# Attention keys spread over partitions by four strided transfers, with channels interleaved by head

## The edit

The weights' columns of the queries and keys, and their biases, are put in another order of channels: within each 32, first all four heads' channel 0, then channel 1, and so on. So the channels of head n (mod 4) stand on every fourth partition, and four transfers, each over 32 partitions with a step of 4, spread all 16 heads. The weights are loaded raw into `wraw`, and GpSimd copies them into the new order once, in the second iteration; the biases are reordered on VectorE and transposed on TensorE. Beside that, ScalarE writes `y2T` ahead of the window keys, TensorE transposes `y2T` one step earlier, VectorE takes `stats` of x1 ahead of a softmax sum and the last window shift behind the addition that makes x4, and `keep_busy` has 2 matmuls for 5 in one place. Context is cut to one line.

```diff
         rowt = sb("rowt", n_rows, C)
+        rowm = sb("rowm", n_rows, C)
+        colm = sb("colm", C, n_rows)
         lncol = sb("lncol", C, 2)
...
+        wraw = Sb[:, 0, 0:5, :].rearrange("p h k -> p (h k)")[:, 0:4 * C].rearrange("p (k n) -> p k n", n=C)
+
         vbdc = sb("vbdc", LC, 2 * NG, 4, 32)
...
         mixb_in = one("mixb_in")
-        fw_pe, fw_dve = one("fw_pe"), one("fw_dve")
+        fw_pe, fw_dve, w_mix = one("fw_pe"), one("fw_dve"), one("w_mix")
         su_pe, su_act, su_dve = one("su_pe"), one("su_act"), one("su_dve")
...
         N_ZERO = 7
-        N_ROW_LOADS, N_COND, N_REST, N_FAR = 13, 3, 5, 4
+        N_ROW_LOADS, N_COND, N_REST, N_FAR = 13, 3, 4, 5
...
             return cols[:, rows[name] + n:rows[name] + n + 1]
+
+        def mixed_col(name, n=0):
+            return colm[:, rows[name] + n:rows[name] + n + 1]
+
+        def by_head(ap):
+
+            return ap.rearrange("p (g j d) -> p g d j", j=4, d=D)
+
+        def mixed(ap):
+
+            return ap.rearrange("p (g d j) -> p g d j", j=4, d=D)
...
             def later_weights():
-                for dst, src in ((wkv[:, :, :], I["L1_xcond_w_kv"].rearrange("p (k n) -> p k n", n=C)),
-                                 (wso[:, :], I["L1_xcond_w_so"]),
-                                 (wq[:, :], I["L1_xcond_w_q"]), (wco[:, :], I["L1_xcond_w_co"]),
+                for dst, src in ((wraw[:, 2, :], I["L1_xcond_w_q"]), (wraw[:, 3, :], I["L1_xcond_w_kv"][:, 0:C])):
+                    sp.dma_start(dst, src).then_inc(w_mix, 16)
+                for dst, src in ((wkv[:, 1, :], I["L1_xcond_w_kv"][:, C:2 * C]),
+                                 (wso[:, :], I["L1_xcond_w_so"]), (wco[:, :], I["L1_xcond_w_co"]),
                                  (wm2[:, :, :], I["L1_xcond_w_m2"].rearrange("(k p) n -> p k n", p=C))):
...
-                for h in range(NH):
-                    sp.dma_start(dst[D * h:D * h + D, :, h % 4, :], src[D * h:D * h + D, :, :]).then_inc(moved, 16)
+                for n in range(4):
+                    sp.dma_start(dst[n:C:4, :, n, :], src[n:C:4, :, :]).then_inc(moved, 16)
...
                     pool.dma_start(dst, src).then_inc(w_fold, 16)
-                for dst, src in ((wada[:, :, :], I["L1_xcond_w_ada"].rearrange("p (k n) -> p k n", n=C)),
+                for dst, src in ((wraw[:, 0:2, :], I["L1_xcond_w_qkv"][:, 0:2 * C].rearrange("p (k n) -> p k n", n=C)),
+                                 (wada[:, :, :], I["L1_xcond_w_ada"].rearrange("p (k n) -> p k n", n=C)),
                                  (gw2[:, :], I["L0_xcond_gate_w2"]),
-                                 (wqkv[:, :, :], I["L1_xcond_w_qkv"].rearrange("p (k n) -> p k n", n=C)),
+                                 (wqkv[:, 2, :], I["L1_xcond_w_qkv"][:, 2 * C:3 * C]),
                                  (wm1[:, :], I["L1_xcond_w_m1"])):
                     pool.dma_start(dst, src).then_inc(w_far, 16)
+
+            def interleave():
+                pool.wait_ge(w_far, 16 * N_FAR)
+                pool.wait_ge(w_mix, 32)
+                for n, dst in enumerate((wqkv[:, 0, :], wqkv[:, 1, :], wq[:, :], wkv[:, 0, :])):
+                    g.tensor_copy(mixed(dst), by_head(wraw[:, n, :])).then_inc(half_ok, 1)
...
                     if live == range(2):
+                        interleave()
                         zeros()
...
             dve.wait_ge(id_ok, 2)
-            v.tensor_reduce(hm[:, :], ident[:, :].rearrange("p (g j d) -> p j g d", j=4, d=D), AX.XY, ALU.add) \
+            v.tensor_reduce(hm[:, :], ident[:, :].rearrange("p (g d j) -> p j g d", j=4, d=D), AX.XY, ALU.add) \
                 .then_inc(hm_ok, 1)
...
                 v.tensor_copy(cols[:, :], bank(3, C, 0, n_rows)).then_inc(su_dve, 1)
-                dve.wait_ge(su_dve, 1)
-                dve.wait_ge(hm_ok, 1)
-                v.tensor_scalar(kb1[:, :], hm[:, :], col("b_qkv", 1), None, ALU.mult).then_inc(hm_ok, 1)
+                dve.wait_ge(w_rows, 16 * N_ROW_LOADS)
+                v.tensor_copy(mixed(rowm[:, :]), by_head(rowt[:, :])).then_inc(hm_ok, 1)
+
+            def mixed_columns():
+                dve.wait_ge(fw_pe, 4)
+                v.tensor_copy(colm[:, :], bank(5, C, 400, 400 + n_rows)).then_inc(hm_ok, 1)
+                dve.wait_ge(hm_ok, 3)
+                v.tensor_scalar(kb1[:, :], hm[:, :], mixed_col("b_qkv", 1), None, ALU.mult).then_inc(hm_ok, 1)
...
                     residual(i1)
+                if 1 in live:
+                    stats(x1_ok, st1_ok, mv1_ok, x1, st1, mv1, i1)
                 if 3 in live:
                     softmax_sum(i3, 1)
-                if 1 in live:
-                    stats(x1_ok, st1_ok, mv1_ok, x1, st1, mv1, i1)
                 if 2 in live:
...
                         fold_values()
+                        mixed_columns()
                 if 1 in live:
...
                     window_shift(i1, 2)
-                    window_shift(i1, 3)
                 if 3 in live and live != range(2, DEPTH):
                     x_after_swiglu(i3)
+                if 1 in live:
+                    window_shift(i1, 3)
...
                 if w == 0:
-                    act.wait_ge(hm_ok, 2)
+                    act.wait_ge(hm_ok, 4)
                     for j in range(4):
...
                     return
-                act.wait_ge(kbd1_in, after(w - 2, 16 * NH))
-                a.activation(k1T[:, :, :], two(bank(1, C, TP, 2 * TP)), ACT.Identity, bias=col("b_qkv", 1)) \
+                act.wait_ge(kbd1_in, after(w - 2, 64))
+                a.activation(k1T[:, :, :], two(bank(1, C, TP, 2 * TP)), ACT.Identity, bias=mixed_col("b_qkv", 1)) \
                     .then_inc(k1T_ok, 1)
...
                 act.wait_ge(pe_S1, after(w - 1, 4))
-                a.activation(q1T[:, :, :], two(bank(1, C, 0, TP)), ACT.Identity, bias=col("b_qkv", 0)) \
+                a.activation(q1T[:, :, :], two(bank(1, C, 0, TP)), ACT.Identity, bias=mixed_col("b_qkv", 0)) \
                     .then_inc(q1T_ok, 1)
...
                 act.wait_ge(pe_ckv, after(w, 1))
-                act.wait_ge(kbdc_in, after(w - 1, 16 * NH))
-                a.activation(kcT[:, :, :], two(bank(3, C, 0, 2 * LC)), ACT.Identity, bias=col("b_kv", 0)) \
+                act.wait_ge(kbdc_in, after(w - 1, 64))
+                a.activation(kcT[:, :, :], two(bank(3, C, 0, 2 * LC)), ACT.Identity, bias=mixed_col("b_kv", 0)) \
                     .then_inc(kcT_ok, 1)
...
                 act.wait_ge(pe_qc, after(w, 1))
-                a.activation(qcT[:, :, :], two(bank(3, C, 0, TP)), ACT.Identity, bias=col("b_q")) \
+                a.activation(qcT[:, :, :], two(bank(3, C, 0, TP)), ACT.Identity, bias=mixed_col("b_q")) \
                     .then_inc(qcT_ok, 1)
...
                     scores_copy(i2, 2)
-                if 1 in live:
-                    window_keys(i1)
                 if 3 in live:
...
                     gated(2, y2T_ok, y2T, 6, of_back)
+                if 1 in live:
+                    window_keys(i1)
                 if 2 in live:
...
                 pe.wait_ge(w_fold, 32)
+                pe.wait_ge(hm_ok, 3)
                 for n in range(NE * 2):
...
                 back_to(bank(3, C, 0, n_rows), rowt[:, :]).then_inc(su_pe, 1)
+
+            def mixed_columns():
+                pe.wait_ge(hm_ok, 2)
+                back_to(bank(5, C, 400, 400 + n_rows), rowm[:, :]).then_inc(fw_pe, 1)
...
                     else:
-                        pe.wait_ge(kbd1_in, after(w - 1, 16 * NH))
+                        pe.wait_ge(kbd1_in, after(w - 1, 64))
                 elif t == 1:
...
                 if t == 0:
-                    pe.wait_ge(kbdc_in, after(w, 16 * NH))
+                    pe.wait_ge(kbdc_in, after(w, 64))
                     pe.wait_ge(qcT_ok, after(w, 1))
...
                     pe.wait_ge(t2_ok, after(i1, 2, 1))
-                    keep_busy(2, 14 if live == range(2) else 5)
+                    keep_busy(2, 14 if live == range(2) else 2)
                 if 3 in live:
...
                         pe.wait_ge(mods_ok, N_MODS)
+                        pe.wait_ge(half_ok, 6)
                     window_qk(i1)
+                if 3 in live:
+                    turned(7, y2T, y2T_ok, i3).then_inc(pe_y2t, 1)
                 if 2 in live:
                     cross_scores(i2, 5)
-                if 3 in live:
-                    turned(7, y2T, y2T_ok, i3).then_inc(pe_y2t, 1)
                 if 0 in live:
...
                         fold_values()
+                        mixed_columns()
                 if 3 in live:
```

## The program it belongs to

```python
qkv = h @ w_qkv + b_qkv                       # window attention
q, k, v = (qkv[:, :, :, 0], qkv[:, :, :, 1], qkv[:, :, :, 2])
scores = jnp.einsum('bnqhd,bnkhd->bnhqk', q, k) / sqrt(D)
...
q = (h @ w_q + b_q).reshape(B, L, H, D)       # attention to the context
kv = (ctx @ w_kv + b_kv).reshape(B, Lc, 2, H, D)
scores = jnp.einsum('bqhd,bkhd->bhqk', q, k) / sqrt(D)
top_s, top_i = jax.lax.top_k(scores, TOPK)
```

## The kernel as it stood

| what | before |
|---|---|
| time, median of 3 | 496.33 us |
| the profiled execution's own time | 491.92 us |
| span of that execution | 490.1 us |
| TensorE matmul (PE) busy | 418.2 us, 85% |
| VectorE (DVE) busy | 372.8 us, 76% |
| ScalarE (ACT) busy | 332.1 us, 68% |
| GpSimd (POOL) busy | 268.2 us, 55% |
| chain that ended last, shares | PE 50%, SPq 13%, DVE 11%, issue 10%, ACT 6%, POOL 5%, DMA 3% |

### Profiler output for the unedited kernel

The page is one execution under the profiler, slowest core; times in us unless marked ns, Lnnn a source line. Parts: engine busy times, 40 slices in busy tenths (PEclk is TensorE's granted clock), DMA queues, the critical chain, the costliest instruction groups (busy, mean ns, idle before and its releaser), DMA issues.

```text
span 490.1 us, 12265 instructions
## 1 busy us (share of the span) xinstructions
PE 418.2 (85%) x3814; PEld 310.8 (63%) x3814; DVE 372.8 (76%) x1982; ACT 332.1 (68%) x785; POOL 268.2 (55%) x436
## 2 busy tenths in 40 slices
PE   8997799679988999799978998999789976686565
PEld 7796585458656965586556756785668555534443
DVE  2431548889999999989996899889999888789610
ACT  2344664567697868887885867887878685466434
POOL 6303114364776477737772676557664675547732
PEclk9998899579998999999999998999999988797699
DMA  8300001000100110011001000101010001100000
GB/s 237 114 1 22 14 9 34 22 25 9 32 11 22 37 32 10 22 36 32 11 22 37 24 13 23 40 9 29 22 43 11 3 24 31 33 0 2 22 1 11
DMA packets 21034, 13.87 MB, mean 28 GB/s; under 512 B 6100, under 2 KB 20490, under 8 KB 20970
## 3 DMA queue, kind: packets, MB, share of 16 engines
q1 hardware_dynamic: 18370, 9.67, 7.3%
q0 software_dynamic: 592, 2.03, 1.3%
q10 hardware_dynamic: 2008, 1.38, 1.0%
HBM read 6.06 MB, written 1.05 MB: 15 GB/s over the span
## 4 chain that ended last, share of the span: by engine, by line
PE 50%; SPq 13%; DVE 11%; issue 10%; ACT 6%; POOL 5%; DMA 3%; POOLq 0%; ACTq 0%; DVEq 0%
PE ps L1232 38%; SPq L348 13%; PE ps L1235 12%; DMA kbd<-k1T 3%; DVE m L759 2%; DVE d L761 2%; ACT p1T L952 1%; DVE S L682 1%; DVE Sb L689 1%; POOL E_ L476 1%; POOL z L452 1%; DVE top L679 1%; ACT d L1073 1%; DVE top L685 1%; POOL ln L449 1%
## 5 line engine op out<-in xcount | busy, mean ns | idle before, releaser
L495 POOL TENSOR_TENSOR E_<-E_,Sb 128x480 f32<-128x480 f32 x64 | 76.9, 1207 | 49.0 <-ACT E_ L933 49.0
L476 POOL TENSOR_TENSOR E_<-S,top 128x480 f32<-128x480 f32 x64 | 63.8, 998 | 21.5 <-DVE top L679 21.5
L689 DVE MATCH_REPLACE8 Sb<-top,S 128x120 f32<-128x120 f32 x256 | 65.7, 269 | 0.0
L682 DVE MATCH_REPLACE8 S<-top,S 128x120 f32<-128x120 f32 x256 | 65.6, 269 | 0.0
L679 DVE MAX8 top<-S 128x8 f32<-128x120 f32 x256 | 52.8, 269 | 4.0 <-ACT S L975 4.0
L685 DVE MAX8 top<-S 128x8 f32<-128x120 f32 x256 | 53.2, 271 | 0.0
L1232 PE MATMUL ps<-kbdc,qcT 32*128 32x480 f32 x128 | 49.7, 615 | 2.6 <-ACT S L975 1.5
L1235 PE MATMUL ps<-ident,E_ 128*120 128x128 f32 (+1 forms) x262 | 42.7, 303 | 7.1 <-DVE x L794 5.2
L1235 PEld LDWEIGHTS ps<-ident,E_ 128*120 128x120 f32 (+1 forms) x262 | 33.1, 151 | 21.1 <-ACT pcT L928 12.4
L933 ACT ACTIVATE E_<-E_ 128x480 f32<-128x480 f32 x64 | 38.2, 609 | 8.3 <-POOL E_ L476 8.2
L928 ACT COPY pcT<-ps 120x512 f32<-120x512 f32 x64 | 36.6, 586 | 7.6 <-PE ps L1235 7.4
(11 more groups left out here) (228 smaller groups left out, 1023.3 us busy)
## 6 DMA issues: line engine op xcount, KB each, us to landing
kbdc<-kcT SPq DMA_DIRECT2D x128, 7.5 KB
kbd<-k1T SPq DMA_DIRECT2D x112, 8.0 KB
ew<-in_L_xcond_e_w ACTq DMA_DIRECT2D x1, 1152.0 KB
xM<-xA SPq DMA_DIRECT2D x8, 128.0 KB, 2.1
xB<-xM SPq DMA_DIRECT2D x8, 128.0 KB
c<-in_ctx SPq DMA_DIRECT2D x8, 120.0 KB, 2.2
vcM<-vcA SPq DMA_DIRECT2D x8, 120.0 KB, 3.1
vcB<-vcM SPq DMA_DIRECT2D x8, 120.0 KB, 2.5
```

Of the source, the lines that this page charges most:

```text
L476: g.tensor_tensor(E_[:, b, h:h + 4, :], S[:, b, h:h + 4, :], top[:, b, h:h + 4, 0:1].to_broadcast([L, 4, LC]), ALU.subtract) \
L495: g.tensor_tensor(E_[:, b, h:h + 4, :], E_[:, b, h:h + 4, :], Sb[:, b, h:h + 4, :], ALU.mult) \
L682: v.match_replace(S1[:, h % 4, :], top[:, b, h, 0:8], S[:, b, h, :], GONE).then_inc(rep1_ok, 1)
L689: v.match_replace(Sb[:, b, h, :], top[:, b, h, 8:16], S1[:, h % 4, :], GONE).then_inc(rep2_ok, 1)
```

## A guess before measuring

TensorE was taken as nearly always at work in steady iterations, waiting for the window keys where the change acts: 496.3 - 12 (seven iterations at 1.7) + 1 (first iterations' work) = 485 us, between 477 and 491.

## Measured

The kernel now needs 4.6% less time.

The changed kernel has a median of 477.70 us in four runs (472.72 to 482.02) against 496.51 us (495.48 to 499.26) before. The ratio is 0.9538, 95% interval 0.946 to 0.9616, or some 23 us less; it is taken from the faster executions alone (472.72 and 475.26 us of the changed kernel), and so isn't quite that of the medians. The execution recorded for the page took 480.15 us.

A forecast was written before the change was run, and what follows sets the result against it.

The forecast's parts named there:

- priced transfers by their number: Spread of the window keys: four transfers at about 0.75 us each are queued in 3 us, where sixteen took 12.09.
- Its rival: Keys' transfers: four times the pieces take four times as long, keys come no sooner, 503 us; slower given 0.07.
- the whole wait for the keys goes: TensorE before the window scores: keys there near 240 us, ending a wait of 12.6 us over seven iterations.
- TensorE would next want `u`: After the window scores: part of the gain is not kept, as TensorE would next want u and q1T; no separate size.
- the keys leave ScalarE 0.80 us later: ScalarE in steady iterations: with y2T written first, it may deliver the window keys 0.80 us later.
- 1.7 us for each of seven iterations: Steady iterations: net saving counted after part of the ended wait is taken up elsewhere; 12 us in all.
- What brings TensorE to the scores earlier: Before the window scores: y2T moves into ScalarE's idle 1.17 us before the keys; no saving stated for it.
- The addition that makes x4: Moved ahead of the last window shift, it ends TensorE's second wait, 1.04 us, by about that much.
- the new work of the first iterations: Four GpSimd copies, a transposition and later zeros in the first iterations: put at 1 us of added time.

## Afterwards

### Why the time fell by twice what was predicted

The main cause is that the window keys reach TensorE before it wants them, because four transfers hold the queue of SyncE for about 3 us where sixteen held it for 11.74. Before, TensorE waited for the keys in each of seven iterations, 12.6 us in all; after, never. With sixteen transfers put back, and everything else of the change kept, the time was 494.15 us and the wait was 12.8 us; with four, timed beside it, it was 477.08.

The keys don't do it alone. The moves of order ahead of the window scores bring TensorE there 1.08 us earlier in an iteration. While the keys set the start, that mostly lengthened the wait: with the moves alone it was 2.01 us where it had been 1.30, an iteration took 49.37 us where it had taken 49.68, and the kernel 492.1 us. With the keys early and no moves the iteration took 49.13 us and the kernel 490.6. With both it takes 47.73, which is 1.95 less where the two alone gave 0.31 and 0.55 in the same iteration, at a mean clock of 0.97. (At the full clock the moves alone gave at most 0.66, in the second iteration.) Two limits stood one behind the other, and each hid part of what lifting the other is worth. The whole times alone wouldn't show this: the two ratios, 0.984 and 0.987, multiply to 0.971 against 0.954 for the whole change, but each has an interval of about 0.014 to either side.

Point by point:

- The forecast priced transfers by their number, so that four are queued in 3 us. That held: 3.24 us in the third iteration. Its rival, that a transfer with four times the pieces takes four times as long, fell: 622 ns with 64 runs, 686 with 16.
- That the whole wait for the keys goes held, and so did that TensorE would next want `u` (a wait of 0.73 us). That the keys leave ScalarE 0.80 us later, behind `y2T`, didn't happen: they begin to be written 24.37 us into the iteration where it was 24.75.
- The step that failed is the size. The forecast was 485 us, 11 less, and some 23 less were measured: it counted 1.7 us for each of seven iterations, 12 in all, as if the seven were alike and TensorE's clock the same before and after. The two traces of the changed kernel show 18.35 and 20.17 us by the seven, 2.6 and 2.9 each.
- In an undisturbed iteration the 1.7 us were nearly right, 1.95, but by luck: two terms were wrong in opposite directions. What brings TensorE to the scores earlier had no size, and is 1.08 us. Of that, 0.37 us is there when TensorE begins the queries and keys, behind the `keep_busy` matmuls, of which there are fewer; the other 0.7 appears at the transposition of `z`, which follows from `y2T` through x3. These two were not tried singly. The addition that makes x4, moved ahead of the last window shift, was given about 1 us. Undone alone it costs 0.34 us an iteration (48.07 against 47.73), since with it moved TensorE waits for ScalarE's exponentials instead.
- What had no term lies in the other iterations. Before, the five middle ones took 6.5 us more than five times 49.68. Of this 1.3 is keys that came later still (waits of 1.65, 1.95 and 1.66 us where the third had 1.30). Another 2.5 is a slower stretch from the scores to the next window values, in three iterations in which the granted clock fell to about half there (11.88, 12.96 and 11.83 us in place of 11.38). The last 2.7 are pauses of TensorE near the start of an iteration, in which the profile shows nothing that it waits for. The longest, in the fifth iteration, cost 1.91 of the 3.0 us by which that is longer than the third:

```profile
264.55 0.32 PE L1232 MATMUL ps<-p1T,ones 128*32 128x64 f32 x7 [1.67 <-issue]
...
301.81 1.89 PE L1232 MATMUL ps<-kbd,q1T 32*64 32x256 f32 x32 [1.95 <-DMA kbd<-k1T]
```

- The pauses are no gain of the change: the fourth iteration of the changed kernel has one too, and takes 49.64 us for it, at the full clock. The other four of its five middle iterations take 47.73 to 47.86, and in none of the five is the stretch from the scores to the window values slower (11.90 to 11.93 us). The pause:

```profile
212.33 0.65 PE L1263 MATMUL ps<-p1T,ones 128*32 128x64 f32 x30 [1.59 <-issue]
```

- For the new work of the first iterations the forecast added 1 us. The runs can't tell it from nothing: the first window values begin at 65.11 and 60.41 us in two traces of the same changed kernel, at 59.90 before. With the moves alone, which have no such work, it was 64.86; with the four transfers alone, which have all of it, 58.80.

Of the 23 us, the traces show 12.0 (478.1 against 490.1) and, in the second trace of the changed kernel, 17.2 (472.9). Part of the rest is that the execution recorded before took 491.92 us, 4.6 under its kernel's median. What the other executions of before did in those 4.6 us no trace shows. The mean granted clock of whole executions points to TensorE's clock: on one chip seven executions of the kernel before had 0.906 to 0.937, median 0.919, and four of the changed kernel 0.931 to 0.956, median 0.937. How much of the rest that makes stays open.

### What to carry to other kernels

When an engine waits for many small transfers of one queue, count transfers and not bytes: a layout that lets one transfer take every fourth partition was worth a reordering of the weights, done once, whose cost no run could tell from the differences between executions. Price two limits in a row together: an earlier arrival at a late buffer and an earlier buffer for a late arrival are each worth less alone, and the sum of the two is not what both give. And before a saving is multiplied by the number of iterations, look at each of them: here the one that was read stood for five that differed by up to 3 us.

### What the runs showed of the hardware

The granted clock fell to half in three of the five middle iterations before, once right behind TensorE's wait of 1.95 us for the keys, until 301.81. Windows of 2 us:

```profile
302.00:304.00 2.00, 2.00 (x33) 1.37 (x30) 1.04 (x2) 1.95 (x7) 0.00 (x0) 0.77 0.07 17
304.00:306.00 2.00, 2.00 (x6) 1.56 (x6) 1.97 (x5) 0.00 (x0) 1.51 (x2) 0.50 0.05 12
```

In the second of them TensorE is fully busy at 0.50 of the clock, 1.2 GHz in place of 2.4: six matmuls in 2 us. But such a wait is neither enough nor needed. The waits of 1.30 us in the third iteration and 1.66 us in the sixth left the clock at 1.00. And with the four transfers alone, where TensorE never waits for the keys, the clock fell to half as well, once behind a stretch in which TensorE was busy throughout:

```profile
182.00:184.00 2.00, 1.99 (x9) 0.94 (x8) 1.26 (x7) 2.00 (x6) 1.10 (x2) 1.00 0.06 16
...
186.00:188.00 2.00, 2.00 (x8) 1.52 (x7) 2.00 (x15) 1.33 (x4) 1.90 (x4) 0.50 0.21 70
```

What brings it down here stays open; in the changed kernel's five middle iterations, in both of its traces, the clock stayed at 1.00, and that is all the runs show.
